# Gates of the expert stages 1, 5 and 7: part of the vector work moved into the experts' loop and into the stages before

## The chip, the cores and the metric

The program runs on one core of one Trainium2 chip. The metric is the device time of one launch, in microseconds (us). TensorE is called PE here, VectorE DVE, ScalarE ACT, GpSimd POOL and SyncE SP. Each runs its own instructions in the order in which they are written, and waits for the others by semaphores.

## The reference, cut to what matters

The input x is 2 images of 64 channels and 64x64 pixels. Eight stages follow, each of the form x = x + f(norm(x)): four mixers (stages 0, 2, 4, 6) and four layers of experts (stages 1, 3, 5, 7). The expert layers of stages 1, 5 and 7 compute, for each of 8192 tokens of 64 features:

```python
logits = tokens @ router            # 8 experts
top two logits -> shares by softmax, combine[token, expert] (0 for the other six)
for e in range(8):
    h = gelu(tokens @ w1[e] + b1[e])   # 64 hidden units (stages 1, 7), 256 in stage 5
    out = out + combine[:, e:e + 1] * (h @ w2[e] + b2[e])
```

Stage 5 adds a bias to the logits. Stage 3 has 4 experts, and its choice comes from a graph attention over 262144 edges. Stage 2, 4 and 6 hold a convolution of 3x3, 5x5 and 7x7 taps.

## The kernel before

A token's features lie on 64 partitions, one image on each half of the 128. The 4096 tokens of an image go in 8 groups n of 512 columns.

**An expert stage** (`ffn_tensor`, `ffn_scalar`, `ffn_vector`) runs over blocks i: group n = i // NH, hidden block k. NH is 4 in stages 1 and 7 and 16 in stage 5. For each block PE does `up(i)` (L520, two matmuls), ACT applies gelu to both halves (L656), PE spreads the shares over the hidden rows (`spread`, L542, into banks 4 and 5), DVE multiplies (L806, called "scaling" here, one pair of instructions a step s; a step is one block in stages 1 and 7, two in stage 5), and PE does `down` (L557), LAG = 8 blocks behind `up`. The first SPREAD_LAG = 6 blocks of `up` run before the first spread. Before scaling s + 1 PE can't spread: L542 waits for scaling s of the same bank.

**The gates** (`gate_vector`) turn logits into shares on DVE, in two halves of the tokens, each half 32 columns of 8 experts (128x256 elements). `largest(h)` finds the largest and the second largest (8 instructions, 9 in stage 5), then signals `gate_in`. ACT takes an exponential of it (`gate_exp`, L620). `second(h)` marks the second choice (4 instructions). `shares(h)` waits for the exponential, forms the shares and splits them into three bf16 parts (`gate_parts`, 11 instructions), and signals. Each instruction waits for the one before it (`link`). PE transposes the parts of one group of tokens (`gates_in(n)`, L528, four small matmuls into bank 7), ACT copies them out (`gate_rows(n)`, L624). Groups 0 to 3 need the first half's shares, 4 to 7 the second half's.

On ACT `gate_exp(0)` stands behind gelu of blocks 0 to 2, `gate_exp(1)` behind that of block 5, and `gate_rows(0)` and `gate_rows(1)` right behind `gate_exp(1)`. Both exponentials need another table than gelu.

Before, DVE does in stages 1, 5 and 7, ahead of the loop: `ffn_spread` (L745 to L754: matrices that depend on weights alone, and a memset of `gate_parts`), then largest(0), second(0), largest(1), shares(0), second(1), shares(1). `gates_at` puts `gates_in(2)` to `gates_in(7)` at steps 1 to 6 behind the first spread.

**What comes ahead.** The logits of stage 5 and 7 come from the end of stages 4 and 6, where the norm of the next stage runs in a chain over the 8 groups: PE L425, ACT L430 and L431, PE L437, ACT L444 (root), DVE L448 (`ln_recip`), PE L457 (`ln_back`), DVE L463 (`ln_scale`), PE L472 (router). In stage 4 this is the loop over k at the end of `l2_vector`, `tail_vector(v, 5, k - 4)`. In stage 6 it is woven into `conv_vector`, whose steps g are the 16 convolution groups (PE L890, DVE L947 and L955), with the taps of the last row and column on DVE (L1428) as `after(t)`. The first `up` of the next stage stands on PE behind all routers.

During stage 1 POOL gathers 128 blocks (L2006) for the graph of stage 3; DVE needs them in stage 2, in `ends_vector`, at group 4 of its convolution (L2183).

## Time and profile before

| | |
|---|---|
| median of 3 runs | 2666.33 us |
| runs from, to | 2662.26, 2668.05 us |
| the profiled execution's own time | 2675.84 us |
| its span | 2674.0 us |
| TensorE clock granted over the span | 0.726 of full speed |
| PE busy | 1372.7 us (51%) |
| DVE busy | 1413.1 us (53%) |
| ACT busy | 637.2 us (24%) |
| POOL busy | 820.0 us (31%) |

No engine is busy for much more than half the span. Which one counts must be read stage by stage: stage 1 lies at about 529 to 676 us of the span, stage 5 at 2033 to 2375 us, stage 7 at 2564 us to the end. The granted clock is 0.50 or 1.00 in short windows, that is 1.2 or 2.4 GHz.

### The profile page before, as it was taken

The page shows a single profiled execution, that of the slowest core. Times are in us where ns is not written, and L with a number is a line of the kernel's source. Part 1 is how long each engine was busy: PE and PEld are TensorE (multiplying, and loading weights), DVE is VectorE, ACT ScalarE, POOL GpSimd, SP SyncE. Part 2 cuts the span into 40 slices and gives each one's busy share as a digit, 9 for nine tenths or more (in the row PEclk, how much of TensorE's full clock was granted, in tenths as well). Part 3 has the DMA queues.
Part 4 walks back from the last instruction along what each step waited for, and adds up shares of the span by engine and source line. Part 5 has one row for each costly group of instructions (what it writes and reads, how often), then busy time and mean ns, then how long its engine had stood idle before and what let it go on. Part 6 is the DMA issues. An engine that isn't in the chain of part 4 may idle for free.

```text
span 2674.0 us, 19577 instructions
## 1 busy us (share of the span) xinstructions
PE 1372.7 (51%) x6758; PEld 604.7 (23%) x6758; DVE 1413.1 (53%) x2047; ACT 637.2 (24%) x1015; POOL 820.0 (31%) x870
## 2 busy tenths in 40 slices
PE   2636422388861000000000005879967999978989
PEld 1433311332340000000000001234533222224432
DVE  7999999956545301101101116655136556567556
ACT  1301200066110000000000004532025666620043
POOL 1000000077337877777777766000000000000000
PEclk8667655589875555555555556989968999989989
DMA  9200000000015111111111110010000000000000
GB/s 396 116 1 1 0 0 0 21 14 14 22 15 24 57 18 20 20 14 20 20 14 20 20 14 9 1 25 0 1 1 4 1 1 1 1 7 0 0 1 32
DMA packets 62635, 63.00 MB, mean 24 GB/s; under 512 B 42820, under 2 KB 56532, under 8 KB 60116
## 3 DMA queue, kind: packets, MB, share of 16 engines
q1 hardware_dynamic: 36532, 52.16, 6.7%
q0 software_dynamic: 26016, 9.69, 3.9%
q8 instruction: 54, 0.88, 0.1%
q14 instruction: 33, 0.27, 0.0%
HBM read 21.68 MB, written 40.11 MB: 23 GB/s over the span
## 4 chain that ended last, share of the span: by engine, by line
PE 32%; POOL 27%; DVE 25%; issue 12%; ACT 1%; DMA 0%; POOLq 0%; DVEq 0%; SPq 0%; ACTq 0%
POOL rows L1861 19%; DVE keys L2124 13%; PE bank L890 9%; PE bank L520 7%; PE bank L557 7%; POOL keys L2006 5%; POOL scratch_start L1853 2%; PE bank L457 2%; DVE x_pair L1428 2%; PE bank L425 2%; PE bank L542 2%; POOL wide L1876 1%; DVE keys L2122 1%; PE bank L553 1%; DVE wide L463 1%
## 5 line engine op out<-in xcount | busy, mean ns | idle before, releaser
L1861 POOL DMA_INDIRECT rows<-scratch_row,idx_ring x544 | 535.0, 983 | 165.7 <-issue 165.7
L806 DVE TENSOR_TENSOR hid<-hid,bank 128x512 f32<-128x512 f32 (+1 forms) x320 | 272.9, 894 | 218.8 <-PE bank L542 217.0
L1510 PE MATMUL bank<-ident,last 128*20 128x128 f32 x3 | 0.8, 410 | 741.3 <-DVEq L1707 741.3
L2124 DVE TENSOR_TENSOR keys<-keys 128x1024 f32<-128x1024 f32 (+1 forms) x388 | 353.3, 952 | 7.3
L656 ACT ACTIVATE hid<-bank,weights_odd 128x512 f32<-128x512 f32 x448 | 281.2, 685 | 176.4 <-PE bank L520 174.8
L1675 DVE COPY idx_ring<-src_i 128x32 int32 (+1 forms) x17 | 3.3, 196 | 548.3 <-DMA rows<-scratch_row,idx_ring 548.2
L520 PE MATMUL bank<-wide,weights_odd 64*128 64x512 f32 x896 | 272.4, 691 | 17.6 <-ACT hid L656 17.5
L557 PE MATMUL bank<-hid,weights_odd 128*64 128x512 f32 x896 | 244.5, 626 | 0.5 <-DVE hid L806 0.5
L842 POOL MEMSET wide<- 128x132 f32 (+2 forms) x3 | 1.0, 333 | 703.9 <-DVEq L1129 336.2
L2006 POOL DMA_INDIRECT keys<-scratch_sorted,weights_odd x128 | 123.5, 965 | 221.2 <-DVEq L2177 179.7
L890 PE MATMUL bank<-wide,weights_even 128*128 128x512 f32 x416 | 186.3, 603 | 1.5 <-issue 1.5
L1510 PEld LDWEIGHTS bank<-ident,last 128*20 128x20 f32 x3 | 0.3, 113 | 741.9 <-DVEq L1707 741.8
L2020 PE MATMUL bank<-ident,keys 128*128 128x128 f32 x224 | 55.1, 428 | 171.4 <-DVEq L2092 171.4
L1529 ACT ACTIVATE keys<-expo 128x128 f32<-128x128 f32 x17 | 5.3, 312 | 561.0 <-DVE expo L1684 561.0
L890 PE MATMUL bank<-wide,keys 128*128 128x512 f32 x288 | 128.0, 601 | 8.8 <-DVEq L1408 8.8
L457 PE MATMUL bank<-weights_even,spread_out 128*128 128x128 f32 x512 | 89.0, 335 | 76.8 <-DVE weights_even L448 46.2
L430 ACT COPY wide<-bank 128x512 f32<-128x512 f32 x64 | 37.5, 586 | 322.5 <-PE bank L425 321.9
L520 PEld LDWEIGHTS bank<-wide,weights_odd 64*128 64x128 f32 x896 | 73.6, 199 | 178.6 <-ACT hid L656 122.1
L425 PE MATMUL bank<-x_pair,centre 128*128 128x512 f32 x128 | 82.1, 734 | 46.0 <-DVEq L2081 29.0
L457 PEld LDWEIGHTS bank<-weights_even,spread_out 128*128 128x128 f32 x512 | 78.8, 238 | 108.5 <-DVE weights_even L448 60.8
L890 PEld LDWEIGHTS bank<-wide,weights_even 128*128 128x128 f32 x416 | 79.2, 193 | 100.2 <-issue 100.1
L947 DVE TENSOR_TENSOR x_pair<-bank,x_pair 64x512 f32<-64x512 f32 x32 | 21.9, 683 | 140.9 <-PE bank L890 140.6
(416 smaller groups left out, 2023.9 us busy)
## 6 DMA issues: line engine op xcount, KB each, us to landing
scratch_sums<-wide SPq DMA_DIRECT2D x12, 2048.0 KB, 35.8
rows<-scratch_row,idx_ring POOLq DMA_INDIRECT x544, 2.4
scratch_sums<-sums SPq DMA_DIRECT2D x17, 384.0 KB, 2.6
scratch_start<-wide SPq DMA_DIRECT2D x2, 2048.0 KB, 9.3
a_dst_e<-scratch_start SPq DMA_DIRECT2D x1, 4096.0 KB, 13.1
keys<-scratch_sorted,weights_odd POOLq DMA_INDIRECT x136, 2.7
x_pair<-in_x SPq DMA_DIRECT2D x1, 2048.0 KB, 8.2
edge_i<-in_L_ffn_edge_index SPq DMA_DIRECT2D x1, 2048.0 KB, 13.1
```

Source lines behind the costliest of these rows:

```text
L425: nc.tensor.matmul(ln_bank(st, n)[:, :], centre[:, :], x_pair[:, group(n)], start=True, stop=True).then_inc(S("centred"), 1)
L457: m = nc.tensor.matmul(ln_bank(st, n)[:, t * P:(t + 1) * P], spread_out[:, t, :], r, start=True, stop=True)
L520: nc.tensor.matmul(bank[(2 * i + b) % 4][:, :], w1[h, k * P:(k + 1) * P], n_pair[h, n * 512:(n + 1) * 512], start=True, stop=True).then_in ...
L542: nc.tensor.matmul(bank[4 + b][:, :], W[st, "spread"][r, j * P:(j + 1) * P], rows_b[r, n, :], start=True, stop=True).then_inc(S("spread"), 1)
L557: m = nc.tensor.matmul(bank[6][b * C:(b + 1) * C, :], W[st, "w2"][:, k, :], hid[:, i % RING, b, :], start=False, stop=(k == NH - 1))
L656: nc.scalar.activation(hid[:, i % RING, b, :], bank[(2 * i + b) % 4][:, :], ACT.Gelu, bias=W[st, "b1"][:, k:k + 1]).then_inc(S("hid"), 1)
L806: v.tensor_tensor(blocks, blocks, bank[4 + b][:, :].unsqueeze(1).broadcast_to([P, KS, 512]), ALU.mult).then_inc(S("scaled"), 1)
L890: m = nc.tensor.matmul(bank[g % 3][:, :], weights(b, px, py), window(b, 8 * t, 8, px, py), start=(n == 0), stop=(n == pairs * pairs - 1))
L1861: g.indirect_dma_start(out=rows[:, b, c, :], out_offset=None, in_=row_d[:, :], in_offset=at(idx_ring[:, b, c:c + 1])).then_inc(s_gath[b], 16)
L2006: g.indirect_dma_start(out=blocks[:, n, :], out_offset=None, in_=sorted_d[:, :], in_offset=at(found_i[:, n:n + 1])).then_inc(S("block_in") ...
L2020: m = nc.tensor.transpose(psum[:, col], keys[:, HALF_IN[n], col], ident[:, :])
L2124: m = v.tensor_tensor(o, p, q, op)
```

## The change

1. `ffn_spread` is split: `spread_parts` (the matrices) and `gates_clear` (the memset and its signal). In stage 5 `spread_parts` now runs on DVE in stage 4, ahead of convolution group 11, in stage 7 in stage 6, ahead of its group 11. `gates_clear` stays at the start of the stage.
2. `first_gates` (largest(0) and second(0)) of stage 5 runs at k = 11 of the last loop of stage 4, that of stage 7 behind convolution group 15 of stage 6, as `after(7)`.
3. In stages 1, 5 and 7 second(1) and shares(1) move into the experts' loop, behind scaling steps 1 and 2. In stage 1 the order ahead of the loop is largest(0), largest(1), second(0), shares(0); in stages 5 and 7 it is largest(1), shares(0).
4. `gates_in` and `gate_rows` of groups 4 to 7 move to steps 4 to 7 (stages 1, 7) and 6 to 9 (stage 5). Groups 2 and 3 stay at steps 1 and 2.
5. The work tile `gt` becomes `gt_early` (first half) and `gt_late` (second half). Stage 3 keeps its order.

```diff
-            return 1 + k if 1 <= k <= 6 else None
+            q = {1: 4, 5: 6, 7: 4}[st]
+            return {1: 2, 2: 3, q: 4, q + 1: 5, q + 2: 6, q + 3: 7}.get(k)
...
-            if st == 3:
+            return largest, second, shares
+
+        def first_gates(v, link, st):
+
+            largest, second, _ = gate_vector(v, link, st)
             largest(0)
             second(0)
-            largest(1)
-            shares(0)
-            second(1)
-            shares(1)
...
-            ffn_spread(v, link, st)
-            split_gates = gate_vector(v, link, st)
+            if st in (1, 3):
+                spread_parts(v, link, st)
+            gates_clear(v, link, st)
+            largest, second, shares = gate_vector(v, link, st)
             if st == 3:
-                largest, second, shares = split_gates
                 for step in range(4):
                     merge_vector(v, link, 0, step)
+            if st in (1, 3):
                 largest(0)
+            if st != 3:
+                largest(1)
+            if st in (1, 3):
                 second(0)
-                shares(0)
+            shares(0)
...
-                if s == LATE + 4:
+                if s == (LATE + 4 if st == 3 else 1):
                     second(1)
-                if s == LATE + 5:
+                if s == (LATE + 5 if st == 3 else 2):
                     shares(1)
...
             def between(g):
+                if g == 11:
+                    spread_parts(v, link, 5)
                 features_vector(v, link, g)
...
                 tail_vector(v, 5, k - 4)
+                if k == 11:
+                    first_gates(v, link, 5)
...
-            conv_vector(v, link, 6, after=lambda t: taps(t + 1) if t < 7 else None)
+            conv_vector(v, link, 6, lambda g: spread_parts(v, link, 7) if g == 11 else None, lambda t: taps(t + 1) if t < 7 else first_gates(v, link, 7))
```

DVE at the end of stage 6, from convolution group 15 on. Before (line numbers of the kernel before):

```order
L955 TENSOR_TENSOR x_pair<-bank,x_pair 64x512
L448 RECIPROCAL weights_even<-weights_even 128x128
L973 TENSOR_TENSOR x_pair<-bank,x_pair 128x64
L463 TENSOR_TENSOR wide<-bank,wide 128x512
L448 RECIPROCAL weights_even<-weights_even 128x128 x2
L463 TENSOR_TENSOR wide<-bank,wide 128x512 x2
L745 TENSOR_TENSOR weights_odd<-ident 64x8
```

And now, from the fifth of the twelve moved instructions on (L967 is the old L955, L451 the old L448, L985 the old L973, L466 the old L463):

```order
L706 TENSOR_TENSOR gt_early<-gt_early,gs 128x256
L707 SCALAR_TENSOR_TENSOR gt_early<-gt_early 128x256
L708 TENSOR_REDUCE gs<-gt_early 128x32
L709 COPY gs<-gs 128x32
L714 TENSOR_TENSOR gt_early<-gt_early,gs 128x256
L715 TENSOR_TENSOR gt_early<-gt_early,order 128x256
L716 TENSOR_REDUCE gs<-gt_early 128x32
L717 TENSOR_TENSOR gt_early<-gt_early,gs 128x256
L451 RECIPROCAL weights_even<-weights_even 128x128
L985 TENSOR_TENSOR x_pair<-bank,x_pair 128x64
L466 TENSOR_TENSOR wide<-bank,wide 128x512
```

The twelve instructions stand between the last sum of group 15 (L967) and the reciprocal of the norm's group 5, so four reciprocals or scalings and the sum of the convolution's last rows now come behind them. In stage 4 the thirteen stand likewise between the reciprocal of group 6 and the scaling of group 6.

PE in the loop of stage 5, from the third `up` behind the first spread on. Before:

```order
L520 MATMUL bank<-wide,weights_odd 128x512 x2
L528 MATMUL bank<-ident_b,gate_parts 64x128 x4
L557 MATMUL bank<-hid,weights_odd 64x512 x2
L520 MATMUL bank<-wide,weights_odd 128x512 x2
L528 MATMUL bank<-ident_b,gate_parts 64x128 x4
L542 MATMUL bank<-rows_b,weights_odd 128x512 x2
L557 MATMUL bank<-hid,weights_odd 64x512 x2
L520 MATMUL bank<-wide,weights_odd 128x512 x2
L528 MATMUL bank<-ident_b,gate_parts 64x128 x4
L557 MATMUL bank<-hid,weights_odd 64x512 x2
```

And now, from the same `up` on:

```order
L523 MATMUL bank<-wide,weights_odd 128x512 x2
L560 MATMUL bank<-hid,weights_odd 64x512 x2
L523 MATMUL bank<-wide,weights_odd 128x512 x2
L545 MATMUL bank<-rows_b,weights_odd 128x512 x2
L560 MATMUL bank<-hid,weights_odd 64x512 x2
L523 MATMUL bank<-wide,weights_odd 128x512 x2
L560 MATMUL bank<-hid,weights_odd 64x512 x2
L523 MATMUL bank<-wide,weights_odd 128x512 x2
L531 MATMUL bank<-ident_b,gate_parts 64x128 x4
L545 MATMUL bank<-rows_b,weights_odd 128x512 x2
```

The transposes of groups 4, 5 and 6 have left steps 3, 4 and 5; the one of group 4 now stands at step 6, ahead of the spread there.

DVE at the start of stage 5's loop, now (before, all of second(1) and shares(1) stood ahead of the first L806, which is L818 here):

```order
L730 CAST gate_parts<-gt_early 128x32x8
L818 TENSOR_TENSOR hid<-hid,bank 128x2x512 x4
L714 TENSOR_TENSOR gt_late<-gt_late,gs 128x256
L715 TENSOR_TENSOR gt_late<-gt_late,order 128x256
L716 TENSOR_REDUCE gs<-gt_late 128x32
L717 TENSOR_TENSOR gt_late<-gt_late,gs 128x256
L818 TENSOR_TENSOR hid<-hid,bank 128x2x512 x2
L722 TENSOR_SCALAR gs<-gs 128x32
```

Scaling steps 0 and 1 (two instructions each) come first, then second(1), scaling step 2, then shares(1) from L722 on.

## Rows read from the trace of the kernel before

**Rows 1.** Page, chain that ended last: share of the span by engine

```profile
PE 32%; POOL 27%; DVE 25%; issue 12%; ACT 1%; DMA 0%; POOLq 0%; DVEq 0%; SPq 0%; ACTq 0%
```

**Rows 2.** Timeline, DVE, stage 6 into 7: start us, us, engine, line, what, count, [idle before]

```profile
2552.54 0.69 DVE L947 TENSOR_TENSOR x_pair<-bank,x_pair 64x512 f32<-64x512 f32 x1 [7.67 <-PE bank L890]
...
2553.99 0.95 DVE L448 RECIPROCAL weights_even<-weights_even 128x128 f32<-128x128 f32 x1
...
2564.09 0.15 DVE L745 TENSOR_TENSOR weights_odd<-ident 64x8 f32<-64x8 f32 x1
...
2566.75 0.27 DVE L754 MEMSET gate_parts<- 128x256 uint32 x1
2567.17 0.42 DVE L698 TENSOR_REDUCE gs<-bank 128x32 f32<-128x256 f32 x1
...
2572.08 0.42 DVE L713 TENSOR_TENSOR gt<-gt,gs 128x256 f32<-128x256 f32 x1
...
2576.06 0.18 DVE L718 TENSOR_SCALAR gs<-gs 128x32 f32<-128x32 f32 x1
...
2579.84 0.29 DVE L726 CAST gate_parts<-gt 128x256 bf16<-128x256 f32 x1
```

**Rows 3.** Timeline, PE and ACT, the same stretch

```profile
2555.84 1.16 PE L457 MATMUL bank<-weights_even,spread_out 128*128 128x128 f32 x8
...
2572.78 0.23 ACT L620 ACTIVATE gs<-gs 128x32 f32<-128x32 f32 x1
...
2580.33 0.23 ACT L620 ACTIVATE gs<-gs 128x32 f32<-128x32 f32 x1
...
2580.98 0.58 ACT L624 CAST rows_b<-bank 64x512 bf16<-64x512 f32 x1 [0.42 <-PE bank L528]
...
2587.75 0.10 PEld L542 LDWEIGHTS bank<-rows_b,weights_odd 24*128 24x128 bf16 x1 [0.29 <-DVE hid L806]
```

**Rows 4.** Timeline, DVE, ACT and PE, stage 4 into 5

```profile
2026.79 0.95 DVE L448 RECIPROCAL weights_even<-weights_even 128x128 f32<-128x128 f32 x1
...
2029.76 0.69 DVE L463 TENSOR_TENSOR wide<-bank,wide 128x512 f32<-128x512 f32 x1 [2.02 <-PE bank L457]
...
2037.61 0.42 DVE L696 TENSOR_TENSOR gt<-bank,weights_odd 128x256 f32<-128x256 f32 x1
...
2042.97 0.42 DVE L713 TENSOR_TENSOR gt<-gt,gs 128x256 f32<-128x256 f32 x1
...
2048.64 0.23 ACT L620 ACTIVATE gs<-gs 128x32 f32<-128x32 f32 x1
...
2051.68 0.60 PE L528 MATMUL bank<-ident_b,gate_parts 128*64 128x128 bf16 x4 [5.65 <-DVEq L729]
...
2052.32 0.58 ACT L624 CAST rows_b<-bank 64x512 bf16<-64x512 f32 x1 [3.45 <-PE bank L528]
```

**Rows 5.** Timeline, PE and DVE, the loop of stage 5, steps 4 and 6

```profile
2066.33 0.39 PE L542 MATMUL bank<-rows_b,weights_odd 24*128 24x512 bf16 x2
...
2066.76 2.35 DVE L806 TENSOR_TENSOR hid<-hid,bank 128x1024 f32<-128x1024 f32 x2 [3.40 <-PE bank L542]
...
2070.98 0.41 PE L528 MATMUL bank<-ident_b,gate_parts 128*64 128x128 bf16 x4
```

**Rows 6.** Timeline, stage 1's loop, and DVE's wait for POOL's gathers in stage 2

```profile
567.52 1.28 DVE L806 TENSOR_TENSOR hid<-hid,bank 128x512 f32<-128x512 f32 x2 [0.66 <-PE bank L542]
...
573.64 1.08 PE L557 MATMUL bank<-hid,weights_odd 128*64 128x512 f32 x4
...
696.23 4.42 DVE L2183 TENSOR_TENSOR keys<-keys,weights_odd 128x4096 f32<-128x4096 f32 x1 [1.92 <-DMA keys<-scratch_sorted,weights_odd]
```

**Rows 7.** Windows: stretch, length, busy PE, PEld, DVE, ACT, POOL, then granted clock, DMA

```profile
2048.00:2052.00 4.00, 0.32 (x4) 0.35 (x4) 3.57 (x10) 0.86 (x2) 0.00 (x0) 0.50 0.01 2
2056.00:2060.00 4.00, 4.00 (x14) 1.40 (x12) 3.67 (x6) 2.69 (x5) 0.00 (x0) 0.54 0.00 0
...
2596.00:2600.00 4.00, 4.00 (x16) 1.09 (x14) 1.28 (x2) 1.73 (x3) 0.00 (x0) 0.62 0.00 0
```

More of the change, by code:

```diff
@@ L256, in program @@
             gate_parts = sb("gate_parts", [P, TPB, 2, 32], BF16, r)
-            gt = [sb(f"gt{i}", [P, NT * 8], F32, r) for i in range(5)]
+            gt_late = sb("gt_late", [P, 5, TPB * 8], F32, r)
+            sb("below_rows_b", [P, 1280 + NT * 4], F32, r)
+            rows_b = sb("rows_b", [C, 8, 512], BF16, r)
+            gt_early = sb("gt_early", [P, 5, TPB * 8], F32, r)
             gs = [sb(f"gs{i}", [P, NT], F32, r) for i in range(4)]
-            rows_b = sb("rows_b", [C, 8, 512], BF16, r)
+            gt = [gt_early, gt_late]
         with region() as r:
@@ L677, in gate_vector, with parts_of @@
             order = (order8 if E == 8 else order4)[:, :].unsqueeze(1).broadcast_to([P, TPB, E])
-            def part(g, h):
-                return g[:, h * n:(h + 1) * n].rearrange("p (t e) -> p t e", e=E)
+            def parts_of(h):
+                return (gt[h][:, i, 0:n].rearrange("p (t e) -> p t e", e=E) for i in range(5))
             def each(g, h):
@@ L688, in largest @@
             def largest(h):
-                d, eq, rest, one, two = (part(g, h) for g in gt)
+                d, eq, rest, one, two = parts_of(h)
                 if st == 3:
@@ L708, in second @@
             def second(h):
-                d, eq, rest, one, two = (part(g, h) for g in gt)
+                d, eq, rest, one, two = parts_of(h)
                 link(v.tensor_tensor(eq, rest, bc(each(0, h)), ALU.is_equal))
@@ L715, in shares @@
             def shares(h):
-                G, eq, rest, one, two = (part(g, h) for g in gt)
+                G, eq, rest, one, two = parts_of(h)
                 v.wait_ge(S("gate_exp"), at(st, "gate_exp") + h + 1)
@@ L808, in ffn_vector @@
                     ready(behind(2))
+                second_half(s)
                 if st == 3:
[L810 removed]
                     for n in range(8):
```

18 lines of the change are left out of this document (9 added, 9 removed).

## The prediction

> **What bounds the kernel now.** I read four views. First the page's chain of work that ended last [rows 1]: PE, POOL and DVE share it, so no engine bounds the whole, and the change must be judged where it acts. Second the timeline where stage 6 ends and stage 7 starts [rows 2, 3]. The chain of waits runs there through the norm's tail, then, on DVE, from 2564.09 (the matrices) through the memset and the first half's gates to the last part at 2580.13 (2579.84 + 0.29), and on to PE's transposes. So DVE is what PE waits for, and the reader should see 16 us of small DVE instructions. But ACT is close behind: its second exponential ends at 2580.56, and it then waits only 0.42 us for PE before it copies the first rows at 2580.98 [rows 3]. Third the same place in stage 5 [rows 4]: the exponential ends at 2048.87, and ACT waits 3.45 us for PE; PE had waited 5.65 us for DVE. Fourth the loops [rows 5, 6]: once started, PE works without a gap and DVE idles (3.40 us before a step in stage 5, 0.66 in stage 1), so there PE bounds.
>
> **Part 1, the matrices (stages 5, 7).** In stage 7 they are 2.66 us (2564.09 to the memset at 2566.75) [rows 2]. They go ahead of the wait for a convolution group, where DVE idles 7.67 us before group 15; groups 11 of stages 4 and 6 have the same form. Cost there nothing. Without that cover they would cost their 2.7 us (some 4 in stage 5).
>
> **Part 2, the first choices, stage 7.** Twelve instructions from 2567.17 to 2572.50: 5.33 us, with their signal 5.4 [rows 2]. They now start at 2553.95, where the reciprocal of norm group 5 (2553.99) started. That reciprocal ends at 2554.94, and PE takes it up at 2555.84 [rows 3], behind the convolution's last rows: 0.9 us of slack. The rest, 5.4 - 0.9 = 4.5 us, delays PE's spread of group 5, and behind it in PE's order the norm of groups 6 and 7, the last routers and the first `up`. The norm's tail is itself the chain, so nothing takes this back. What is late next is not DVE's gates (they lose 2.7 + 5.4 us of work) but ACT: both exponentials stand behind gelu, gelu behind `up`, `up` behind the tail. The second exponential ends at 2580.56 + 4.5 = 2585.1, and the first copy starts there instead of at 2580.98: **+4.1 us**. DVE's shares(0), behind the first exponential (2573.01 + 4.5 = 2577.5), takes 4.1 us (2576.06 to 2580.13) to 2581.7 and is done before ACT.
>
> **Part 2, stage 5.** Thirteen instructions from 2037.61 to 2043.39, 5.8 us [rows 4]. They start behind the reciprocal of group 6, at 2027.74, and end at 2033.6. DVE would have idled 2.02 us there; the scaling of group 6 moves from 2029.76 to 2033.6, +3.8, and so does the first `up`. The second exponential ends at 2048.87 + 3.8 = 2052.7; the copy stood at 2052.32: **+0.4**. Here ACT's 3.45 us of waiting absorb nearly all, but the 3.45 us that DVE could have given back are lost with it.
>
> **Part 3, second(1) and shares(1) into the loop.** second takes 1.8 us, shares 4.1. Ahead of the loop they cost little: in stage 7 PE waits 0.29 us for the first scaling [rows 3], which goes (**-0.3**), since between the first parts and the first spread PE and ACT are busy with two transposes, two copies and an `up`. In the loop shares(1) stands between scaling 2 and 3, and PE needs both.
>
> Stage 5: a transpose of 0.41 us overlaps its neighbours, I take 0.25 us each. The spread of step 4 comes at 2066.33 + 0.4 - 2 x 0.25 = 2066.2, scaling 2 ends at 2066.76 - 0.1 + 2.35 = 2069.0 and shares(1) at 2073.1. PE reaches the transposes of group 4 at 2070.98 + 0.4 - 3 x 0.25 = 2070.6 [rows 5] and gets them at 2073.3: **+2.7 us** idle. Behind it on PE stand spread, `down` and every `up`, so it isn't regained; the three transposes come back as work later.
>
> Stage 1: scaling 1 ends at 566.86, second(1) at 568.7, scaling 2 at 570.0, shares(1) at 574.1, scaling 3 at 575.5. `down` of step 4, behind the spread that needs scaling 3, moves from 573.64 to 575.9 [rows 6]: 2.2, and one transpose more behind it, 2.4 us. But the stage's end has 1.9 us of cover: DVE waits 1.92 us in stage 2 for POOL's gathers [rows 6]. Left: **+0.5**.
>
> Stage 7: its first loop steps ran at 1.2 GHz, to about 2599.0 (0.62 over 2596 to 2600) [rows 7]. At half the clock PE's matmuls of a step last about twice as long, and shares(1) fits in: **0**. At 2.4 GHz it would cost stage 1's 2.4.
>
> **Sum.** 0.5 + 0.4 + 2.7 + 4.1 - 0.3 = 7.4 us, +0.28%. On the profiled execution 2675.84 + 7.4 = 2683.2. That execution took 9.5 us more than the median; the terms are waits of single places and hold for both, so on the median 2666.33 + 7.4 = 2673.7 us.
>
> **A rule against this forecast.** In stage 5 PE sits idle 5.65 us ahead of the transposes, and the granted clock is 0.50 behind it until about 2059.7 (0.54 over 2056 to 2060), which costs some 2.8 us against full clock [rows 4, 7]. Moved, the last early `up` ends at 2049.8 and shares(0) at 2050.3, so that idle piece shrinks to under 1 us, though 2.3 us for ACT's copy follow. The Trainium skill (TensorE: Matmul & The Clock Gate, What's actually happening) says that the throttled clock is the default and activity releases it; by that the shorter pause speaks for the change, and the sum would be 7.4 - 2.8 = 4.6 us.
>
> **Rivals.**
> - *The clock returns sooner.* PE is still only busy a third of the time between the tail and the loop, which speaks against it; stage 7's stretch to 2599.0 is the longest of the three, which speaks for a shorter one next time. Stage 5 saves 2.8; stage 7's first steps save some 4.5 but then pay 2.4 for shares(1). 7.4 - 2.8 - 2.1 = +2.5: 2668.8.
> - *The clock returns later, or stage 7's stall shows.* Stage 5 slow for as long as stage 7 is (+5, less the 2.7 us stall that then fits in), or +2.4 in stage 7, alone or together: +2.4 to +4.8 more, 2676 to 2678.5.
> - *It does what it says and the tail absorbs the choices.* That needs DVE slack of 5.4 us where rows show 0.9, and 5.8 where they show 2.0. Then the copies start at the second exponentials: -0.4 and -3.45, the rest as above: 0.5 + 2.7 - 0.3 - 3.85 = -0.95: 2665.4.
> - *Faster, through the clock of stages 5 and 7.* The same absorption, and the gates then come 3.45 us sooner in stage 5 and PE's pause is so short that 2.4 GHz holds through both starts. Worth 2.8 in stage 5 and about 7.9 in stage 7 (16 us at half speed), less 2.4: -0.95 - 8.3 = -9.2: 2657.1. It decides from a tail delay under 1 us. Nothing in the rows of the tail supports that.
>
> **How the numbers follow.** Forecast 0.53, own range 2671 to 2677; later clock or stall 0.14; sooner clock 0.20; absorbed 0.06; faster 0.05; anything else 0.02. A measurement of this kernel tells 0.2% (5.3 us) from no change: slower begins at 2671.7, faster at 2661.0. Slower: 0.50 of the forecast, 0.14 and 0.01 = 0.65. Same: 0.20 + 0.06 + 0.03 = 0.29. Faster: 0.05 + 0.01 = 0.06. The range 2665.5 to 2680.5 leaves out the faster case, half of the absorbed one and the edges.
>
> **What the changed profile would show.** End of stage 6: the moved choices right behind group 15's sums, then the reciprocal near 2559.4 relative to the same group 15, PE's spread of group 5 4.5 us later, and an ACT copy that waits for no PE. Stage 5: scaling of group 6 with no idle before it, `up` 3.8 us later, PE idle under 1 us ahead of the transposes but over 2 us for ACT's copy, and in step 6 PE waiting 2.7 us for shares(1). Stage 1: the same wait at step 4, about 2 us, and DVE's wait for the gathers gone or near 0. Wrong would be: a reciprocal of group 5 that PE doesn't wait for, a granted clock of 1.00 from the first transposes on, or no wait for the second half's parts.

## The result, and the profile after

| | before | change |
|---|---|---|
| median, runs of the first comparison | 2663.64 us (5 runs, 2662.26 to 2668.05) | 2685.44 us (5 runs, 2677.95 to 2686.77) |
| ratio, 95% interval | | 1.0066 [1.0051, 1.0081] |
| median, beside the experiments (the change once more) | 2673.43 us (23 runs, 2664.74 to 2680.16) | 2688.32 us (6 runs, 2680.4 to 2691.19) |
| ratio, 95% interval | | 1.0056 [1.0038, 1.0073] |
| the profiled execution | 2675.84 us | 2686.77 us |

The change makes the kernel slower by 15 to 18 us, 2.0 to 2.4 times what was forecast (7.4), and the median lies above the range. The direction was right, the size was not. Two further traces of the kernel before (2672.46 and 2674.76 us) and one of the change (2688.69 us) were taken with the experiments. Medians of the kernel before differ from one comparison to the next (2662.5 to 2673.4), so only ratios of one comparison are used for times, and for causes the length of stretches in the traces.

In the kernels below the lines of the program stand 3 to 16 higher than before. In the change L448 is L451, L457 is L460, L463 is L466, L520 is L523, L528 is L531, L542 is L545, L557 is L560, L620 and L624 are L624 and L628, L656 is L660, L806 is L818, L890 is L902. In runs with more lines some stand 2 higher again: in e10 the spread of the norm is L462, in e7 and e12 ACT's exponential and copy are L626 and L630.

The page's chain that ended last, share of the span by engine, answers to [rows 1]. PE has 36% where it had 32%:

```profile
PE 36%; DVE 25%; POOL 23%; issue 10%; ACT 2%; POOLq 0%; DMA 0%; DVEq 0%; SPq 0%; ACTq 0%
```

**Stage 4 into 5**, timeline of the change, DVE, PE and ACT (start us, us, engine, line, what, count, [idle before]); it answers to [rows 4]:

```profile
2025.61 0.95 DVE L451 RECIPROCAL weights_even<-weights_even 128x128 f32<-128x128 f32 x1
...
2031.77 0.42 DVE L717 TENSOR_TENSOR gt_early<-gt_early,gs 128x256 f32<-128x256 f32 x1
2032.23 0.69 DVE L466 TENSOR_TENSOR wide<-bank,wide 128x512 f32<-128x512 f32 x1
...
2033.84 2.08 PE L460 MATMUL bank<-weights_even,spread_out 128*128 128x128 f32 x8 [3.95 <-DVE weights_even L451]
...
2051.38 1.85 PE L523 MATMUL bank<-wide,weights_odd 64*128 64x512 f32 x4 [2.52 <-ACT hid L660]
...
2053.25 1.26 ACT L660 ACTIVATE hid<-bank,weights_odd 128x512 f32<-128x512 f32 x2 [0.77 <-PE bank L523]
2054.53 1.28 ACT L624 ACT_TABLE_LOAD   x1
2055.83 0.23 ACT L624 ACTIVATE gs<-gs 128x32 f32<-128x32 f32 x1
2055.97 0.56 ACT L628 CAST rows_b<-bank 64x512 bf16<-64x512 f32 x1
```

The choices run from 2026.47 to 2032.2, as long as forecast (5.8 us), and the scaling of norm group 6 starts at 2032.23 with no idle before it. New to the forecast is PE: it waits 3.95 us and then takes 2.08 us for the eight matmuls of a spread (the norm's step L460, not the spread of the shares), at a low clock. In the kernel before the same spread waited 0.48 us and took 1.16, and the clock from 2030 to 2052 was 0.86 where it is 0.60 in the change (rows of before; those of the change stand further down):

```profile
2031.55 1.16 PE L457 MATMUL bank<-weights_even,spread_out 128*128 128x128 f32 x8 [0.48 <-DVE weights_even L448]
```

```profile
2030.00:2052.00 22.00, 10.83 (x64) 6.04 (x60) 18.57 (x49) 13.34 (x19) 3.12 (x6) 0.86 0.07 10
```

The four matmuls of `up` at 2051.38 take 1.85 us, where such four take 1.13 at full clock. The first copy (2055.97) follows ACT's second exponential, as forecast, but that exponential is 8.4 us later, and not 3.8 (2055.83 for 2048.64, and the change was 1.2 us ahead of before when the stretch began).

**Stage 5, loop**, DVE and PE of the change, where step 6 stands in [rows 5]:

```profile
2072.01 0.17 DVE L722 TENSOR_SCALAR gs<-gs 128x32 f32<-128x32 f32 x1
...
2075.79 0.29 DVE L730 CAST gate_parts<-gt_late 128x256 bf16<-128x256 f32 x1
2076.19 0.41 PE L531 MATMUL bank<-ident_b,gate_parts 128*64 128x128 bf16 x4 [2.40 <-DVEq L733]
```

PE waits 2.40 us for shares(1); the forecast had 2.7.

**Stage 6 into 7 and its loop**, DVE, PE and ACT of the change; it answers to [rows 2, 3]:

```profile
2558.24 0.69 DVE L959 TENSOR_TENSOR x_pair<-bank,x_pair 64x512 f32<-64x512 f32 x1 [7.67 <-PE bank L902]
...
2564.59 0.42 DVE L717 TENSOR_TENSOR gt_early<-gt_early,gs 128x256 f32<-128x256 f32 x1
2565.05 0.95 DVE L451 RECIPROCAL weights_even<-weights_even 128x128 f32<-128x128 f32 x1
...
2566.05 2.08 PE L460 MATMUL bank<-weights_even,spread_out 128*128 128x128 f32 x8 [4.44 <-DVE weights_even L451]
2567.92 3.16 PE L428 MATMUL bank<-x_pair,centre 128*128 128x512 f32 x4
...
2592.43 0.23 ACT L624 ACTIVATE gs<-gs 128x32 f32<-128x32 f32 x1
2592.57 0.56 ACT L628 CAST rows_b<-bank 64x512 bf16<-64x512 f32 x1
...
2607.28 0.41 PE L531 MATMUL bank<-ident_b,gate_parts 128*64 128x128 bf16 x4 [1.27 <-DVEq L733]
2608.22 1.11 PE L545 MATMUL bank<-rows_b,weights_odd 24*128 24x512 bf16 x2 [0.53 <-DVE hid L818]
2609.26 1.98 PE L560 MATMUL bank<-hid,weights_odd 128*64 128x512 f32 x4
```

The reciprocal starts 6.81 us behind group 15's sums where it was 1.45, so 5.4 later; the spread of norm group 5 (4.44 us of waiting) runs in 2.08 us, again at a low clock (0.57 over 2563 to 2571 below). And in the loop, where the forecast had no wait, PE waits 1.27 and 0.53 us for shares(1) and the scaling behind it, and the next four `down` matmuls take 1.98 us instead of 1.08.

The windows of the change show the same by the clock (stretch, length, busy PE, PEld, DVE, ACT, POOL, then granted clock, DMA share, GB/s); they answer to [rows 7]:

```profile
2030.00:2052.00 22.00, 14.66 (x46) 8.32 (x48) 10.93 (x28) 9.70 (x14) 2.68 (x6) 0.60 0.06 10
2052.00:2062.00 10.00, 7.12 (x25) 2.14 (x22) 2.93 (x5) 6.99 (x11) 0.00 (x0) 0.50 0.00 0
...
2563.00:2571.00 8.00, 4.95 (x12) 2.83 (x12) 3.48 (x8) 1.08 (x2) 0.00 (x0) 0.57 0.00 0
2587.00:2598.00 11.00, 7.37 (x22) 2.41 (x22) 3.33 (x8) 8.22 (x13) 0.00 (x0) 0.53 0.01 1
2608.00:2615.00 7.00, 6.79 (x18) 1.79 (x20) 2.57 (x6) 2.03 (x4) 0.00 (x0) 0.51 0.00 0
```

**Stage 1**, PE in the loop and DVE's read of the gathers, in the change; it answers to [rows 6]:

```profile
573.18 0.41 PE L531 MATMUL bank<-ident_b,gate_parts 128*64 128x128 bf16 x4 [1.42 <-DVEq L733]
574.11 0.90 PE L545 MATMUL bank<-rows_b,weights_odd 24*128 24x512 bf16 x2 [0.52 <-DVE hid L818]
...
696.59 4.43 DVE L2199 TENSOR_TENSOR keys<-keys,weights_odd 128x4096 f32<-128x4096 f32 x1
```

PE waits 1.42 + 0.52 us, the stage ends 2.3 us later (forecast 2.4), DVE's wait for the gathers is gone, and the read starts at 696.59 instead of 696.23: +0.4 (forecast +0.5). The two other traces of the kernel before have it at 696.23 and 695.36.

**Where the time went.** Two stretches carry the comparison. Stretch 5 runs from DVE's scaling of norm group 5 (2026.00 in the kernel before) to a spread of PE in the steady loop (2089.15). Stretch 7 runs from the sums of convolution group 15 (2552.54) to a spread in the steady loop (2640.37). Each has the first copy of shares by ACT in it. All values in us, worked out from the start times of these instructions:

| kernel | stretch 5, first copy | stretch 5 | stretch 7, first copy | stretch 7 |
|---|---|---|---|---|
| before, three traces | 26.32, 25.89, 26.33 | 63.15, 62.92, 63.14 | 28.44 (three times) | 87.83, 86.33, 87.82 |
| change, two traces | 31.15, 31.13 | 70.27, 70.26 | 34.33, 34.86 | 93.17, 93.16 |
| e1, choices back | 22.78 | 63.77 | 27.93 | 83.78 |
| e2, loop back | 31.13 | 67.79 | 34.53 | 88.41 |
| e3, choices only | 31.10 | 67.75 | 34.43 | 88.31 |
| e4, loop only | 26.32 | 67.22 | 28.44 | 86.75 |
| e5, fill 6 and 7 passes | 28.22 | 67.07 | 38.25 | 96.55 |
| e10, fill 6 and 5 passes | 28.21 | 67.21 | 31.48 | 89.78 |
| e6, stage 7's choices earlier | 31.30 | 70.37 | 27.87 | 83.72 |
| e7, in pieces, two traces | 22.81, 22.77 | 59.59, 59.64 | 27.93, 27.92 | 81.35, 81.35 |
| e8, earlier copies | 21.31 | 59.55 | 21.11 | 78.52 |
| e12, e8 with stage 1 as before | 21.30 | 62.43 | 21.11 | 80.16 |
| e9, stage 7's loop back | 31.12 | 70.25 | 34.86 | 89.53 |
| e11, stage 1's loop back | 31.32 | 70.36 | 34.86 | 93.16 |

The change costs 7.1 us in stretch 5 and 5.3 in stretch 7, together 12.4, and in stage 1 from 0.4 to 2.9 us. The mean of its two traced executions is 13.4 us over the mean of the three of before (2687.7 and 2674.4), so the traces are accounted for. Whole times of single traces are not compared for other kernels: from the read of the gathers to the start of stretch 5 the traces take 1321.0 (e5) to 1333.7 us (e2), the three of before 1328.1 to 1329.8, in no order that the edits explain. The same code can also differ inside a stretch: stages 5 and 7 are the same in e8 and e12, and their stretches differ by 2.9 and 1.6 us.

### The profile page after: what moved, and what is told of

It is laid out like the page before. It is cut to its first block, busy times and chain, and to the rows that moved or that the text cites. A ratio compares the mean times of both kernels' runs of the same rounds, so it can differ in the third digit from the quotient of the medians.

```text
span 2685.0 us, 19574 instructions
## 1 busy us (share of the span) xinstructions
PE 1378.0 (51%) x6758; PEld 605.3 (23%) x6758; DVE 1410.4 (53%) x2047; ACT 636.4 (24%) x1015; POOL 817.3 (30%) x870
## 4 chain that ended last, share of the span: by engine, by line
PE 36%; DVE 25%; POOL 23%; issue 10%; ACT 2%; POOLq 0%; DMA 0%; DVEq 0%; SPq 0%; ACTq 0%
POOL rows L1877 19%; DVE keys L2140 13%; PE bank L902 9%; PE bank L523 8%; PE bank L560 7%; PE bank L460 2%; POOL scratch_start L1869 2%; PE bank L428 2%; PE bank L545 2%; DVE x_pair L1444 2%; POOL wide L1892 1%; PE bank L556 1%; DVE wide L466 1%; ACT hid L660 1%; DVE keys L2138 1%
## 5 line engine op out<-in xcount | busy, mean ns | idle before, releaser
L818 DVE TENSOR_TENSOR hid<-hid,bank 128x512 f32<-128x512 f32 (+1 forms) x320 | 272.9, 895 | 234.8 <-PE bank L545 233.4
L660 ACT ACTIVATE hid<-bank,weights_odd 128x512 f32<-128x512 f32 x448 | 280.8, 684 | 182.1 <-PE bank L523 180.4
L523 PE MATMUL bank<-wide,weights_odd 64*128 64x512 f32 x896 | 274.5, 695 | 17.5 <-ACT hid L660 17.4
L560 PE MATMUL bank<-hid,weights_odd 128*64 128x512 f32 x896 | 246.6, 631 | 0.5 <-DVE hid L818 0.5
L902 PE MATMUL bank<-wide,weights_even 128*128 128x512 f32 x416 | 185.2, 600 | 1.3 <-issue 1.3
L902 PE MATMUL bank<-wide,keys 128*128 128x512 f32 x288 | 127.9, 601 | 8.8 <-DVEq L1424 8.8
L460 PE MATMUL bank<-weights_even,spread_out 128*128 128x128 f32 x512 | 90.9, 340 | 80.8 <-DVE weights_even L451 52.4
L523 PEld LDWEIGHTS bank<-wide,weights_odd 64*128 64x128 f32 x896 | 73.6, 199 | 180.7 <-ACT hid L660 120.8
L460 PEld LDWEIGHTS bank<-weights_even,spread_out 128*128 128x128 f32 x512 | 80.6, 243 | 112.8 <-DVE weights_even L451 67.3
L902 PEld LDWEIGHTS bank<-wide,weights_even 128*128 128x128 f32 x416 | 78.8, 192 | 99.2 <-issue 99.1
```

Source lines behind the costliest of these rows:

```text
L460: m = nc.tensor.matmul(ln_bank(st, n)[:, t * P:(t + 1) * P], spread_out[:, t, :], r, start=True, stop=True)
L523: nc.tensor.matmul(bank[(2 * i + b) % 4][:, :], w1[h, k * P:(k + 1) * P], n_pair[h, n * 512:(n + 1) * 512], start=True, stop=True).then_in ...
L560: m = nc.tensor.matmul(bank[6][b * C:(b + 1) * C, :], W[st, "w2"][:, k, :], hid[:, i % RING, b, :], start=False, stop=(k == NH - 1))
L660: nc.scalar.activation(hid[:, i % RING, b, :], bank[(2 * i + b) % 4][:, :], ACT.Gelu, bias=W[st, "b1"][:, k:k + 1]).then_inc(S("hid"), 1)
L818: v.tensor_tensor(blocks, blocks, bank[4 + b][:, :].unsqueeze(1).broadcast_to([P, KS, 512]), ALU.mult).then_inc(S("scaled"), 1)
L902: m = nc.tensor.matmul(bank[g % 3][:, :], weights(b, px, py), window(b, 8 * t, 8, px, py), start=(n == 0), stop=(n == pairs * pairs - 1))
```

## The experiments

All ratios are to the kernel before, run beside them. e1 to e12 are all edits of the change; what each undoes or adds is said with it, and dots in a diff stand for lines that are not shown.

**The change once more.**

> The change itself once more, beside the same runs of the kernel before as the experiments. Theory A and the sum of the two profiles (+7.1 us in stage 5, +5.3 in stage 7, +0.4 behind stage 1): +12 us, +0.45%. If the first comparison's +0.66% is the true size: +17 us.

Measured 2688.32 us, ratio 1.0056 [1.0038, 1.0073], that is 15.0 us, between the two sizes expected. Both stretches come out as in the first trace. Stage 1 does not: behind the same wait, 1.11 us here, the clock falls and the next `up` takes 2.08 us instead of 1.13 (PE timeline of this run):

```profile
572.81 0.41 PE L531 MATMUL bank<-ident_b,gate_parts 128*64 128x128 bf16 x4 [1.11 <-DVEq L733]
573.75 0.89 PE L545 MATMUL bank<-rows_b,weights_odd 24*128 24x512 bf16 x2 [0.53 <-DVE hid L818]
574.57 1.08 PE L560 MATMUL bank<-hid,weights_odd 128*64 128x512 f32 x4
575.58 2.08 PE L523 MATMUL bank<-wide,weights_odd 64*128 64x512 f32 x4
```

The read of the gathers then starts at 699.12: +2.9 us.

**e1, choices back** (part 2 undone):

```diff
-                if k == 11:
-                    first_gates(v, link, 5)
...
-            if st in (1, 3):
-                largest(0)
+            largest(0)
...
-            conv_vector(v, link, 6, lambda g: spread_parts(v, link, 7) if g == 11 else None, lambda t: taps(t + 1) if t < 7 else first_gates(v, link, 7))
+            conv_vector(v, link, 6, lambda g: spread_parts(v, link, 7) if g == 11 else None, lambda t: taps(t + 1) if t < 7 else None)
```

> The changed kernel with its part 2 undone: the first half's choices of stages 5 and 7 stand again at the start of their stage; matrices ahead and second half in the loop as in the change. Theory A (the choices in the norm's tail hold up PE by 3.7 and 5.4 us less slack, and PE, idle there, falls to 1.2 GHz, so that tail and first ups are slow as well): most of the loss of stages 5 and 7, 12 us in the profiles, goes; what is left is the loop's 2.7 us in stage 5 and some 2 in stage 7, less 3 us for the matrices in each: the kernel before +0 to +4 us. Rival B (shares(1) in the loop is the main loss): +10 us or more over the kernel before stays. Rival C (the loss lies outside stages 5 and 7): about as the changed kernel, +15 us.

Measured 2674.56 us, ratio 1.0005 [0.9992, 1.0018], +1.3 us, as theory A said. Without the choices in the tails the loss is gone: stretch 5 is 6.5 us shorter than in the change, stretch 7 9.4.

**e2, loop back** (part 3 undone):

```diff
-            return {1: 2, 2: 3, q: 4, q + 1: 5, q + 2: 6, q + 3: 7}.get(k)
+            return 1 + k if 1 <= k <= 6 else None
...
+            if st != 3:
+                second(1)
+                shares(1)
```

> The changed kernel with its part 3 undone: second(1) and shares(1) ahead of the loop again, transposes at steps 1 to 6. Theory A: the changed kernel less its waits for shares(1), 2.5 us in stage 5 and 3 to 5 in stage 7 (stage 1's are covered by the gathers), so +10 to +13 us over the kernel before. Rival B: +0 to +4 us.

Measured 2680.96 us, ratio 1.0031 [1.0018, 1.0045], +8.3 us, which lies between theory A (10 to 13) and the rival (0 to 4). In the trace the waits cost what theory A said: stretch 5 is 2.5 us shorter than in the change, stretch 7 4.8.

**e3, choices only** (part 2 alone: parts 1 and 3 undone; the edits are those of e2 and `spread_parts` back at the stage's start).

> Part 2 alone: the first choices of stages 5 and 7 in the stages before, everything else as before. The matrices stand behind the tail again, and DVE still reaches the first parts no later than ACT's second exponential plus 2 us. Theory A: as the run with part 3 undone plus up to 2 us, +10 to +15. Rival B: near 0.

Measured 2685.15 us, ratio 1.005 [1.0029, 1.0072], +13.4 us, as theory A said. In the stretches e2 and e3 agree within 0.1 us, so with the choices in the tails the matrices ahead are worth nothing.

**e4, loop only** (part 3 alone: the edits of e1, and `spread_parts` back).

> Part 3 alone: second(1) and shares(1) of stages 1, 5 and 7 in the loop, nothing in earlier stages. Theory A: the waits at shares(1) alone: stage 5 +2.7, stage 7 0 to +3, stage 1 at most +0.5 behind the gathers, and the matrices' cost as before: +2 to +6 us. Rival B: +10 us or more.

Measured 2681.42 us, ratio 1.003 [1.0015, 1.0044], +8.0 us, more than theory A (2 to 6) and less than the rival. The loop alone lengthens stretch 5 by 4.1 us; stretch 7 is 1.1 us shorter than in two traces of before and 0.4 longer than in the third. Stretch 5 holds more than the wait. PE waits 2.40 us for shares(1) as in the change, but here the clock falls behind it (PE and a window of e4; the four `down` matmuls take 1.98 us where the change took 1.08):

```profile
2074.51 0.41 PE L531 MATMUL bank<-ident_b,gate_parts 128*64 128x128 bf16 x4 [2.40 <-DVEq L733]
...
2075.17 1.98 PE L560 MATMUL bank<-hid,weights_odd 128*64 128x512 f32 x4
```

```profile
2075.00:2079.00 4.00, 4.00 (x14) 0.96 (x13) 2.35 (x2) 0.54 (x1) 0.00 (x0) 0.57 0.00 0
```

e1 shows the same wait and fall (0.58 over 2071 to 2075), and costs as much behind its first copy. Against e1 the matrices ahead are worth 3.5 us in stretch 5 and 3.0 in stretch 7: without the choices in the tail, DVE's gates are again what the copy waits for, and that term had been set at nothing.

**e6, stage 7's choices ahead of group 15** instead of behind it:

```diff
-            conv_vector(v, link, 6, lambda g: spread_parts(v, link, 7) if g == 11 else None, lambda t: taps(t + 1) if t < 7 else first_gates(v, link, 7))
+            conv_vector(v, link, 6, lambda g: spread_parts(v, link, 7) if g == 11 else first_gates(v, link, 7) if g == 15 else None, lambda t: taps(t + 1) if t < 7 else None)
```

> The change with stage 7's first choices one place earlier on DVE, ahead of convolution group 15, where DVE idles 7.67 us, instead of behind it; the logits of groups 0 to 3 are there by then. Theory A (only the place is wrong, not the move): stage 6's tail ends as in the kernel before, stage 7's first copy 0.4 us earlier than before instead of 5.9 later; 5 to 7 us less than the change, so +5 to +7 over the kernel before. Rival B: no gain over the change beyond 1 us, since the gates behind it wait for the loop.

Measured 2679.24 us, ratio 1.0028 [1.0013, 1.0043], 7.5 us over before, about as theory A said. The same twelve instructions, one group earlier, lie in the 7.67 us in which DVE waits for PE; 2.49 of them are left. Stretch 7 falls to 83.72, and stretch 5 stays at 70.37. By the ratios half of the loss was the place of these twelve.

**e5 and e10, PE kept busy in the tails.** The change with matmuls of 128x512 whose result nobody uses, where PE waits for DVE: 6 passes before the last spread of stage 4, and 7 (e5) or 5 (e10) before that of norm group 5 in stage 6.

```diff
+                if k == 13:
+                    pe.wait_ge(S("s4_att"), 8)
+                    for _ in range(FILL5):
+                        nc.tensor.matmul(bank[0][:, :], centre[:, :], x_pair[:, 0:512], start=True, stop=True)
```

> The change with matmuls whose result nobody reads (128x512, into a bank that is free) on PE while it waits for the moved choices: 6 in stage 4 ahead of the last spread of the norm, 7 in stage 6 ahead of that of group 5. It adds work and takes no wait away. Theory A (of the delay, the part above DVE's own 3.7 and 4.5 us, 1.7 and 1.9 us, comes from PE falling to 1.2 GHz while it idles): the granted clock stays at 1.00 through the tail, the last scaling of the norm comes 3.7 us late in stage 5 instead of 4.4, the first up too instead of 5.7, in stage 7 4.6 instead of 6.4; 2 to 5 us less than the change in all. Rival D (the excess comes from the longer order on DVE, not from the clock): same as the change or slower by the added matmuls.

> The change with the idle pieces of PE in the two norm tails filled with passes of 128x512 whose result nobody uses, as in the fill before, but 5 passes in stage 7 in place of 7, so that they end no later than the reciprocal of group 5. Theory (PE falls to 1.2 GHz because it stands still in the tail, and the tail then runs at that clock): granted clock 1.00 through both tails, in stage 5 first copy some 3 us sooner than in the change, in stage 7 tail end +4.5 in place of +6.4, and the ratio 2 to 4 us under the change's, 1.004 to 1.005. Rival (the clock of stage 7 falls where it falls, with the fill or without): stage 5 as with the earlier fill, stage 7 slow again before the first transposes, ratio 1.0055 to 1.0065.

Measured: e5 2688.08 us, ratio 1.0065 [1.0045, 1.0085], no gain, against its theory; e10 2677.27 us, ratio 1.0031 [1.0017, 1.0046], somewhat better than its theory. In stretch 5 both end 3.1 to 3.2 us sooner than the change. In stretch 7 they differ. The seven passes last 6.28 us and end at 2560.9, 1.7 us behind the reciprocal (2559.2); the clock falls at 2567.1 all the same (0.64 over 2566 to 2570), and the stretch grows to 96.55. Why it falls there, behind a tail in which PE hardly stood (15.67 us busy of the 16 from 2550 on), isn't explained. The five passes end with the reciprocal (2569.4), the clock holds through the tail, and the stretch is 89.78. PE and the windows of e10:

```profile
2041.74 1.05 PE L462 MATMUL bank<-weights_even,spread_out 128*128 128x128 f32 x8
...
2564.92 4.56 PE L929 MATMUL bank<-x_pair,centre 128*128 128x512 f32 x10
2569.43 1.16 PE L462 MATMUL bank<-weights_even,spread_out 128*128 128x128 f32 x8
```

```profile
2036.00:2056.00 20.00, 14.96 (x65) 7.68 (x65) 12.03 (x30) 10.20 (x15) 2.69 (x6) 0.98 0.06 11
...
2567.00:2574.00 7.00, 6.92 (x38) 3.40 (x36) 3.04 (x8) 2.43 (x5) 0.00 (x0) 1.00 0.00 0
```

The same spreads take 1.05 and 1.16 us where the change took 2.08, at 0.98 and 1.00 of the clock where it had 0.60 and 0.57. No instruction of the program was moved, work was only added, and e10 is 6.7 us faster than the change by the ratios (0.0025 x 2670; the intervals just overlap) and 6.5 by the two stretches. So it is shown that PE's standing still in the tails makes the tails slow, and that this is part of the loss: in stage 5 by both runs, in stage 7 by e10 alone. How large the part is in the median is known no better than those intervals allow.

**e9, stage 7's loop back** (second(1) and shares(1) of stage 7 ahead of the loop, the edit of e2 with `st == 7`).

> The change with the second half's shares of stage 7 alone ahead of the loop again; stages 1 and 5 as in the change. Theory (the stall at the transposes of group 4 in stage 7 costs about 5.3 us, where the forecast had 0): PE waits there no more than 0.3 us for the first scaling, the stretch from convolution group 15 to the steady loop is 5 us shorter than in the change, and the ratio to the kernel before is 1.003 to 1.004 where the change has 1.0056 to 1.0066. Rival (that time was the clock's, not the stall's; the forecast's 0): the stretch stays within 1.5 us of the change's, ratio 1.0055 or more.

Measured 2679.23 us, ratio 1.0045 [1.0029, 1.006]. Stretch 7 is 89.53, 3.6 us shorter than in the change. The stall costs something, against the forecast's 0, and less than the 5 expected of undoing it, since with it undone PE waits 2.35 us for the second copy and runs at 1.2 GHz until 2607.

**e11, stage 1's loop back** (the same with `st == 1`).

> The change with the second half's shares of stage 1 alone ahead of the loop again; stages 5 and 7 as in the change. Theory (the stall in stage 1 makes the granted clock fall again behind it in about half of the executions, at 575 to 582, and then costs 3 to 5 us where the forecast had 0.5): the start of stage 2's gathers stands within 0.3 us of the kernel before, no slow piece between 565 and 670, and the ratio is about 0.001 under the change's, 1.0045 to 1.005. Rival (the late ends of stage 1 in some executions have nothing to do with the stall): they come here too, with a slow piece at 575, and the ratio stays at 1.0056 or more.

Measured 2684.91 us, ratio 1.0062 [1.0049, 1.0075]. The trace agrees with the theory: no wait in stage 1, no slow piece at 575, and the gathers are read at 696.13. The ratio is the rival's. An interval of 0.0013 either way can't tell 2 us from nothing, so what stage 1 adds on the median stays open: in the eight traces that have the loop form there the gathers are read from 0.1 us sooner to 5.1 us later than before (2.4 on average), in the edits without it within 0.3 us (e8, which has another order, aside; a trace of before itself is 0.9 sooner), but this ratio gives none of that back.

**e7, in pieces**, and once more. Choices where they were before, matrices ahead, and second(1) and shares(1) of stages 5 and 7 given out behind each scaling from step 1 on, 5 instructions a step in stage 5 and 3 in stage 7; the transposes of groups 4 to 7 start at step 10 and 8. Stage 1 has nothing in its loop, as before.

```diff
-            q = {1: 4, 5: 6, 7: 4}[st]
+            if st == 1:
+                return 1 + k if 1 <= k <= 6 else None
+            q = {5: 10, 7: 8}[st]
...
+                elif s >= 1 and st != 1:
+                    for _ in range(5 if st == 5 else 3):
+                        next(late, None)
```

> The run with the first choices back (matrices ahead, second half in the loop), with second(1) and shares(1) of stages 5 and 7 cut in pieces of 5 and 3 instructions behind steps 1 on, and the transposes of groups 4 to 7 from steps 10 and 8 on; stage 1 as in the kernel before. Theory A (the loop's cost is the block of 4.1 us between two scalings, 2.5 us in each stage): no wait for parts in the loop, 4 to 5 us less than the run with the choices back, that is 3 to 4 us under the kernel before. Rival E (any vector work in the loop costs its own time, since DVE is then what PE waits for): as the run with the choices back or slower.

> The version in pieces once more, beside the others of this call. If its ratio of 0.997 was no chance it comes out between 0.9955 and 0.9985 again; if it was, at 1.0005 as the kernel with the choices alone undone.

Measured 2664.57 us, ratio 0.997 [0.9954, 0.9986], and 2659.24 us, ratio 0.9969 [0.9955, 0.9983]. This beats both kernels, by 8 us against the kernel before, twice the gain expected; by the stretches it is 3.5 us in stage 5 and 5.0 to 6.5 in stage 7. ACT in stage 5 of the second run:

```profile
2041.94 0.23 ACT L626 ACTIVATE gs<-gs 128x32 f32<-128x32 f32 x1
2042.08 0.56 ACT L630 CAST rows_b<-bank 64x512 bf16<-64x512 f32 x1
```

The first copy starts on the heels of the second exponential, 3.5 us sooner than before, and no PE wait for shares follows in the loop. This is the 3.45 us that the prediction said DVE could have given back.

**e8 and e12, earlier copies.** e7 with stage 7's choices ahead of group 15, shares(0) ahead of largest(1), and on ACT the second exponential of stages 5 and 7 one block later (the first of stage 7 behind block 0); e12 leaves stage 1 in the order of before.

```diff
-                if i == 3 and st != 3:
+                if i == (0 if st == 7 else 3) and st != 3:
...
+                if i == SPREAD_LAG + 1 and st in (5, 7):
+                    gate_exp(1)
```

> The pieces of the earlier version (the second half's shares of stages 5 and 7 a few instructions behind each scaling), and the choices put where nobody waits for them: stage 7's ahead of convolution group 15, where DVE idles, stage 5's behind the norm's tail; shares(0) ahead of largest(1); ACT's first exponential of stage 7 behind its first gelu and the second one of stages 5 and 7 one gelu later, so that the first copy of shares does not wait for it. Theory (what counts is when the first copy comes and whether PE then waits in the loop): first copies some 5 us sooner than in the kernel before in stage 5 and 7 us in stage 7, with no stall behind them, and 0.5 to 1 more lost in the order of ACT's work: about 11 us under the kernel before, a ratio of 0.996. Rival (the time between tail and loop goes back to a slow clock, whatever the order): the same as the pieces alone, a ratio of 0.997 to 0.999, and a slow stretch that starts sooner and lasts as long behind the first copy.

> The version with the earlier first copies (pieces, choices of stage 7 ahead of convolution group 15, shares(0) ahead of largest(1)), with stage 1 in the order of the kernel before. Theory (that version was no faster than the pieces alone because its new order in stage 1 made PE wait at the start of the loop, and the clock there stayed at 0.50 until 581 instead of 565, which cost 7.5 us): stage 1 ends as in the kernel before, the stretch from convolution group 15 to the steady loop of stage 7 keeps its gain of 9 us, and the ratio is 0.995 to 0.9965. Rival (the earlier copies are paid back elsewhere): the ratio stays at 0.999 to 1.0, with stage 1 at the time of the kernel before.

Measured: e8 2666.27 us, ratio 0.9996 [0.9978, 1.0013]; e12 2667.38 us, ratio 0.9992 [0.9983, 1.0001]. Neither reaches e7, and e12's ratio is the rival's. In e8 the reordered stage 1 came up to full clock only at 581 (window of e8), in the kernel before at 565, and the gathers were read at 703.95, 7.7 us late:

```profile
565.00:581.00 16.00, 15.48 (x48) 4.04 (x44) 6.05 (x11) 5.18 (x9) 12.04 (x14) 0.50 0.08 13
```

e12 takes that back (696.45), and still has no gain. Its copy comes at 2043.82, 5 us sooner than before, but the postponed exponential now stands in front of ACT's next copy of rows and PE waits for that (ACT, then PE of e12):

```profile
2043.82 0.58 ACT L630 CAST rows_b<-bank 64x512 bf16<-64x512 f32 x1
...
2049.77 0.23 ACT L626 ACTIVATE gs<-gs 128x32 f32<-128x32 f32 x1
...
2053.18 0.60 PE L531 MATMUL bank<-ident_b,gate_parts 128*64 128x128 bf16 x4 [2.28 <-ACT rows_b L630]
```

Behind that wait the clock is at 0.50 again (2053 to 2059) and most of the 5 us is paid back: stretch 5 is 62.43, against 59.6 in e7. In e8, the same code in stage 5, the same wait of 2.28 us has a clock of 1.00 behind it, and the stretch is 59.55, no shorter than e7's with a copy 1.5 us sooner. So the theory that earlier copies pay is not borne out in stage 5. In stage 7 the stretch is 1.2 us shorter than in e7. Stretch 7 of e12 is also 6 to 8 us shorter than before, and the ratio shows 2 us in all; where the rest goes is open.

**Two more traces of the kernel before.**

> The kernel before once more, for a second trace of it. Theory (the profile on which the forecast was built had an unusually long slow stretch at the start of stage 7, 23.9 us of it, so that its stage 7 was 4 to 6 us longer than is usual, and the change looks cheaper against it than it is): the slow stretch at the start of stage 7 lasts 10 to 17 us here and the stretch from convolution group 15 to the steady loop is 3 to 6 us shorter than in the first profile. Rival (the long stretch is this kernel's rule): 20 us or more at a low clock again, and the stretch within 1 us of the first.

> A third trace of the kernel before, with the same two readings: 10 to 17 us at a low clock and a stretch 3 to 6 us shorter by the one theory, 20 us or more and no shorter by the other.

The theory fell: three of three traces of before have a slow stretch of 20 us or more at the start of stage 7, and stretch 7 is 1.5 us shorter in the second and the same in the third. Windows of the second and the third trace:

```profile
2573.00:2594.00 21.00, 16.76 (x52) 5.15 (x52) 14.04 (x35) 11.89 (x19) 0.00 (x0) 0.51 0.00 1
```

```profile
2574.00:2598.00 24.00, 19.94 (x62) 5.95 (x62) 14.92 (x37) 13.43 (x22) 0.00 (x0) 0.50 0.00 1
```

## Why the prediction was wrong, by its steps

- **Stage 5, front: +0.4, measured +4.8.** This is the step that failed most. Its shift of DVE was right (scaling of group 6 at +3.65 against 3.8, once the start of the stretch is taken off), and so was ACT's 3.45 us of slack. Missing was PE: it waits 3.95 us in the tail and takes up its spread, routers and `up` at a low clock (0.60 over 2030 to 2052), so the last scaling is 4.4 us later, the first `up` 5.8 and the second exponential 8.4, of which ACT's slack takes 3.45. The fill shows the size: with the clock held the first copy comes 2.9 us sooner (28.2 for 31.1), +1.9 instead of +4.8; the 1.5 us left over the forecast are not taken apart. The tail's shift was added as DVE time alone, with PE's speed taken as given.
- **The rule weighed in the prediction.** It counted on a shorter pause behind the tail for 2.8 us, sum 4.6. The 5.65 us ahead of the transposes did go, 2.88 us for ACT's copy follow, and a new pause of 3.95 us opened ahead of both, in the tail. The rule of the Trainium skill (TensorE: Matmul & The Clock Gate, What's actually happening), that the throttled clock is the default and activity releases it, agrees with the trace when it is asked of the right pause: 0.60 over 2030 to 2052 in the change, 0.98 over nearly the same work with the fill. In stage 7 it agrees with e10 and not with e5, whose clock fell behind a busy tail. Applied to the pause that the change opened, it speaks against the change.
- **Stage 5, loop stall: +2.7, measured +2.3** (7.1 less 4.8). Right in place and mechanism, and the wait in size (2.40). That the whole term came out small is partly luck: behind the same wait the clock fell in e1 and e4, and the term was 4.1 us there.
- **Stage 7, front: +4.1, measured +5.9** (+6.4 in the second trace)**.** The reciprocal came 5.36 us later (forecast 5.4) and the spread of group 5 4.5 (forecast 4.5). The other 1.8 us are the same fall of the clock, 0.57 over 2563 to 2571; e10 holds the clock and has its first copy at 31.48, +3.0.
- **Stage 7, loop: 0, measured -0.6 in sum against two traces of before (+0.9 against the third), of two large parts.** The `up` that starts at 2599.40 in the kernel before is 6.1 us nearer to the first copy, since two transposes have left and the slow stretch ends sooner (10 us of it where before has 20 to 24). Then PE waits for shares(1), the clock falls, and 5.6 us are lost. The rival that the clock returns sooner had this with 4.5 gained and 2.4 paid. The wait itself is 1.8 us; the rest is work at 1.2 GHz behind it (0.51 over 2608 to 2615) and the moved transposes. The statement that shares(1) fits into slow steps was wrong, because its steps were no longer slow.
- **First scaling wait of stage 7: -0.3.** ACT's second copy is now what the first spread follows; no row isolates it.
- **Stage 1: +0.5, measured +0.4 in one trace and +2.9 in the other (e11: -0.1 with it undone).** The wait and the cover were right. Not seen was that the same wait can bring the clock down behind it.
- **Matrices, at nothing.** Right in the change (e2 against e3); e1 against e4 shows they are worth 3 to 3.5 us once nothing delays the tail.
- **The sum.** 0.4 + 7.1 + 5.3 = 12.8 us by the first trace; the ratios 1.0066 and 1.0056 are 17.6 and 15.0 us. Part of the difference lies in which executions were traced: the three traces of before are 2672 to 2676 us, while its fastest run took 2658.65, and none that fast was traced. What those do better stays open, and so do 2 to 5 us of the ratio. The experiments show the same: against the mean of the three traces of before, the ratio of each is 1.3 (e7) to 7.7 us (e3) above what its two stretches give (e8, with its late stage 1, aside). So the stretches show where time goes, and not the whole of what the median does.

The choice at fault was one of method. Each delay was followed along DVE and ACT, while PE's time per matmul was read from the rows of before. All places where the sum failed are places where the change makes PE stand still. The list of signs of being wrong shows the same gap: none of its three came (PE waited for the reciprocal and for the second half's parts, and the clock was low at the first transposes), since none of them looked at the clock in the tail.

## What to carry to other kernels

Work moved on a vector engine into a tail that TensorE waits in costs its own length and then TensorE's speed behind the wait; put it where the vector engine waits for TensorE (here ahead of group 15, half of the loss). Where work must go into a loop that TensorE bounds, give it out in pieces smaller than the idle time of one step and move its readers back until it is surely there. When forecasting, list every new wait of TensorE, and price what follows it at half the clock as well as at full.

## What the runs showed of the hardware

- A wait of PE in a dense loop, of 1.9 us (1.42 + 0.52) or 1.6 (1.11 + 0.53), was followed by a fall of the granted clock in some executions and not in others: in stage 1 of the change not, of the same kernel once more yes, at 575.6. In stage 7 a wait of 1.8 us was followed by 0.51 in the change and by no fall in e6, and in stage 5 one of 2.4 us by none in the change and by 0.57 in e4. So a term of this kind is a range from one execution to the next, 0.4 to 2.9 us in the two traces of the change.
- Matmuls that compute nothing made the kernel 0.25% faster than the change (e10 against it, intervals just overlapping), and two passes more in stage 7 lost that again (e5, the ratio 0.0034 above e10).
- A change of ACT's table costs 1.3 us from gelu's end (2054.51) to the exponential's start (2055.83), nearly all of it the load of 1.28 us. The Trainium skill (ScalarE: Activation LUTs, What ACT_TABLE_LOAD costs) gives 1283 ns for the load, which the trace agrees with, and adds a drain to 2.66 us, which it doesn't show here. An exponential of the gates with both loads takes 2.8 us of ACT, so its place decides when the rows can be copied.
